# Norms by logarithm and exponential, both score halves behind the turns of q and k, and feed-forward input staged and normalised on ScalarE

**Trace summary.** The page is one execution under the profiler, slowest core; times in us unless marked ns, Lnnn a source line. Parts: engine busy times, 40 slices in busy tenths (PEclk is TensorE's granted clock), DMA queues, the critical chain, the costliest instruction groups (busy, mean ns, idle before and its releaser), DMA issues. The chain is left out here.

```text
span 4476.9 us, 99468 instructions
## 1 busy us (share of the span) xinstructions
PE 3652.9 (82%) x32450; PEld 2817.7 (63%) x32642; DVE 3835.1 (86%) x8839; ACT 2839.6 (63%) x5178; POOL 2175.2 (49%) x2780
## 2 busy tenths in 40 slices
PE   5775888888888888888888888888888888888886
PEld 3443666666666666666666666666666666666664
DVE  7996888888888888888888888888888888888886
ACT  4553666666666666666666666666666666666664
POOL 2332645545545545545554455554545455455452
PEclk8997999999999999999999999999999999999998
DMA  1001000000000000000000000000000000000000
GB/s 47 0 0 35 21 0 0 0 0 4 24 0 0 0 0 4 24 0 0 0 0 4 24 0 0 0 0 4 23 0 0 0 0 4 3 0 0 0 0 19
DMA packets 29050, 26.73 MB, mean 6 GB/s; under 512 B 8596, under 2 KB 26306, under 8 KB 27618
## 3 DMA queue, kind: packets, MB, share of 16 engines
q1 hardware_dynamic: 28898, 24.85, 2.2%
HBM read 22.75 MB, written 2.10 MB: 6 GB/s over the span
## 5 line engine op out<-in xcount | busy, mean ns | idle before, releaser
L1116 POOL TENSOR_TENSOR b_qk<-b_qk,b_other 128x512 f32<-128x512 f32 x768 | 967.3, 1281 | 866.4 <-DVE b_other L881 866.4
L1123 POOL TENSOR_TENSOR b_qk<-b_qk,b_inv 128x512 f32<-128x512 f32 x768 | 776.6, 1043 | 604.3 <-DVE b_inv L126 604.3
L1008 ACT ACTIVATE b_sq<-b_proj 128x512 f32<-128x512 f32 x768 | 457.4, 596 | 651.9 <-PE b_proj L1160 615.0
L1210 PE MATMUL b_mix<-b_y,b_wvo 128*128 128x128 f32 x6144 | 764.2, 283 | 77.8 <-ACT b_y L1026 77.8
L1210 PEld LDWEIGHTS b_mix<-b_y,b_wvo 128*128 128x128 f32 x6144 | 722.9, 196 | 129.2 <-ACT b_y L1026 123.1
L879 DVE TENSOR_TENSOR b_qk<-b_proj,b_table 128x512 f32<-128x512 f32 x768 | 525.4, 684 | 121.2 <-ACT b_sq L1008 119.3
L1019 ACT ACTIVATE b_kT<-b_turned 64x512 f32<-64x512 f32 x768 | 453.0, 590 | 258.3 <-PE b_turned L1169 253.8
L1158 PE MATMUL b_proj<-b_w_hi,b_x_hi 128*128 128x512 f32 x768 | 367.6, 479 | 252.1 <-DVE b_other L881 180.6
L881 DVE TENSOR_TENSOR b_other<-b_proj,b_table 128x512 f32<-128x512 f32 x768 | 523.3, 681 | 0.0
L884 DVE TENSOR_REDUCE b_ss<-b_sq 128x8 f32<-128x512 f32 x768 | 487.6, 677 | 0.0
L1199 PE MATMUL b_scores<-b_kT,b_qT 128*32 128x128 f32 x12288 | 415.1, 276 | 49.4 <-issue 49.4
(11 more groups left out here) (222 smaller groups left out, 6808.8 us busy)
## 6 DMA issues: line engine op xcount, KB each, us to landing
b_wqk<-in_Wqkv_dram SPq DMA_DIRECT2D x6, 1024.0 KB, 5.6
b_wvT<-in_WvT_dram SPq DMA_DIRECT2D x6, 512.0 KB, 7.8
b_wo<-in_Wo_dram SPq DMA_DIRECT2D x6, 512.0 KB, 9.6
a_xin<-in_xT_dram SPq DMA_DIRECT2D x1, 2048.0 KB, 7.8
a_xtok<-in_x_dram SPq DMA_DIRECT2D x8, 256.0 KB, 6.7
out_dram<-c_tok SPq DMA_DIRECT2D x8, 256.0 KB, 2.3
b_wqk<-in_W_dram SPq DMA_DIRECT2D x6, 341.0 KB, 3.0
b_qk_scale<-in_qk_scale_dram SPq DMA_DIRECT2D x6, 128.0 KB, 5.6
```

Source lines behind the costliest of these rows:

```text
L1008: act.activation(sq[:, j, :], proj[j % 2][:, :], ACT.Square).then_inc(squared.sem, 1)
L1116: pool.tensor_tensor(qk[:, i, j, :], qk[:, i, j, :], other[:, j, :], ALU.add).then_inc(rope_summed.sem, 1)
L1123: pool.tensor_tensor(x, x, inv[:, i, 8 * j:8 * j + 8].unsqueeze(2).to_broadcast([P, 8, DH]), ALU.mult).then_inc(normed.sem, 1)
L1210: mm = pe.matmul(mix[:, 0, 0:P], wvo[:, 2 * c + h, :], y[:, c, h, :], start=(h == 0 and c == 0), stop=(h == 1 and c == PAIRS - 1))
```

**Old kernel.**

- time, median of 3 runs: 4479.01 us (4477.56 to 4482.86)
- the profiled execution: 4478.67 us, span 4476.9 us
- TensorE (PE) busy: 3652.9 us, 82%
- VectorE (DVE) busy: 3835.1 us, 86%
- ScalarE (ACT) busy: 2839.6 us, 63%
- GpSimd (POOL) busy: 2175.2 us, 49%
- granted TensorE clock, mean: 0.967

**Computes.**

```python
def attn_layer(x, Wqkv, qs, ksc, Wo):       # 16 heads of 64
    q, k, v = split_heads(x @ Wqkv)
    q = l2norm(q) * qs
    k = l2norm(k) * ksc
    q = q * cos * scale + rotate_half(q) * sin * scale
    k = k * cos * inv + rotate_half(k) * sin * inv
    out = local_attention(q, k, v)          # windows of 32, each looks at itself and the one before
    return merge_heads(out) @ Wo

def ffn_layer(x, g, bln, W1, b1, W2, b2):   # 128 -> 2 * 341 -> 128
    mu = x.mean(-1, keepdims=True)
    var = ((x - mu) ** 2).mean(-1, keepdims=True)
    xn = (x - mu) / jnp.sqrt(var + 1e-05) * g + bln
    hg = xn @ W1 + b1
    a, gate = jnp.split(hg, 2, -1)
    return a * jax.nn.gelu(gate, approximate=False) @ W2 + b2

for i in range(6):
    x = attn_layer(shift_tokens(x), Wqkv[i], q_scale[i], k_scale[i], Wo[i]) + x
    x = ffn_layer(shift_tokens(x), ln_g[i], ln_b[i], W1[i], b1[i], W2[i], b2[i]) + x
```

**Patch.**

- q and k norms, and the layer norm's root: instead of the bit trick with three Newton steps on VectorE, ScalarE takes the logarithm and then exp(-0.5 log), and VectorE does one Newton step. In the feed-forward tile the four variances are columns 32 to 35 of the same operands. VectorE looks for the row maxima between the clamp and the Newton step.
- Both score halves come straight after the turns of q and k. The turns of q (0 and 1) come before projections 2 and 3; the turn of the keys and the window mixes come behind the scores. ScalarE's copies follow the new order.
- Feed-forward input is copied by ScalarE instead of VectorE, and normalised there as scale * x + shift; its two turns use the `turned` banks instead of a `proj` bank, and the first two chunks of the feed-forward product exchange their banks.
- The table set with logarithm and exponential is loaded ahead, once at the start and behind each set of Gelus.

```diff
@@ vector @@
-                    if prev and t == 2:
-                        wait(dve, attn_added, it * TILES - 1)
-                        for h in range(2):
-                            ...
-                            cp = dve.tensor_copy(xf[ch, :], at_slot(ch, before)[:, PAD - h:PAD - h + L])
-                        cp.then_inc(f_staged.sem, 1)
...
-                    if cur:
-                        tick(dve.tensor_scalar(ss[:, :], ss[:, :], 1e-24, None, ALU.max))
-                        lanes.append((tick, ss[:, :], inv[:, i, :], half[:, :]))
...
-                    if lanes:
-                        rsqrt(dve, lanes)
-                    if prev and t == 3:
-                        for k in range(TILES):
-                            st = dve.tensor_scalar(xn[:, k, :], xn[:, k, :], mv[:, k, 0:1], dev[:, k:k + 1], ALU.subtract, ALU.mult)
-                        st.then_inc(f_normed.sem, 1)
+                    if cur or prev and t == 3:
+                        x, y, h = ss[:, cols], inv[:, i, cols], half[:, cols]
+                        dve.tensor_scalar(x, x, 1e-24, None, ALU.max).then_inc(norm_step.sem, 1)
...
+                    if l1:
+                        for j in range(2):
+                            wait(dve, scored, n - 1, j)
+                            dve.tensor_reduce(half_heads(top, j), s3[j], AX.X, ALU.max).then_inc(top_found.sem, 1)
+                    if cur or prev and t == 3:
+                        wait(dve, rooted, round)
+                        dve.scalar_tensor_tensor(out=h, in0=y, scalar=-0.5, in1=y, op0=ALU.mult, op1=ALU.mult).then_inc(norm_step.sem, 1)
+                        wait(dve, norm_step, round, 1)
+                        dve.tensor_tensor(h, h, x, ALU.mult).then_inc(norm_step.sem, 1)
+                        wait(dve, norm_step, round, 2)
+                        dve.scalar_tensor_tensor(out=y, in0=h, scalar=1.5, in1=y, op0=ALU.add, op1=ALU.mult).then_inc(norm_step.sem, 1)
+                    if prev and t == 3:
+                        wait(dve, norm_step, round, 3)
+                        dve.scalar_tensor_tensor(out=shift[:, :], in0=mv[:, :, 0], scalar=-1.0, in1=inv[:, i, 32:],
+                                                 op0=ALU.mult, op1=ALU.mult).then_inc(f_norm_step.sem, 1)
@@ scalar @@
+            act.preload_act_table_set("natural_log_exp_and_others")
...
+                    if l1:
+                        place_qk(0)
+                        place_qk(1)
                     if cur and t < TILES - 1:
                         stage(t + 1)
                     if cur:
                         square(2)
                         square(3)
+                    if prev and t == 2:
+                        ...
+                            cp = act.activation(xf[ch, :], at_slot(ch, before)[:, PAD - h:PAD - h + L], ACT.Identity)
+                        cp.then_inc(f_staged.sem, 1)
...
                     if l1:
-                        place_qk(0)
-                        place_qk(1)
                         place_qk(2)
-                    if l2:
-                        place(0)
-                        place(1)
+                        place_qk(3)
+                    if cur or prev and t == 3:
+                        cols, round = norm_columns(prev, t, cur, n, it)
+                        wait(act, norm_step, round, 0)
+                        act.activation(log[:, cols], ss[:, cols], ACT.Ln).then_inc(logged.sem, 1)
+                        wait(act, logged, round)
+                        wait(act, normed, round - 2)
+                        act.activation(inv[:, i, cols], log[:, cols], ACT.Exp, scale=-0.5).then_inc(rooted.sem, 1)
                     if l1:
-                        place_qk(3)
                         ...
+                    if l2:
+                        place(0)
+                        place(1)
...
                     if l1:
                         for j in range(2):
                             wait(act, subtracted, n - 1, j)
                             act.activation(prob[:, 8 * j:8 * j + 8, :], prob[:, 8 * j:8 * j + 8, :], ACT.Exp).then_inc(exped.sem, 1)
                     if prev and t == 3:
+                        wait(act, f_norm_step, it - 1)
+                        for k in range(TILES):
+                            cp = act.activation(xn[:, k, :], xn[:, k, :], ACT.Identity, scale=inv[:, i, 32 + k:33 + k], bias=shift[:, k:k + 1])
+                        cp.then_inc(f_normed.sem, 1)
+                        wait(act, f_back, it - 1)
+                        for x in (xn_hi[:, :], xnT):
+                            act.activation(x, flat(turned[0]), ACT.Identity, scale=vec[:, LN_G:LN_G + 1],
+                                           bias=vec[:, LN_B:LN_B + 1]).then_inc(f_scaled.sem, 1)
+                    if prev and t == 3:
                         for c in range(len(CHUNKS)):
                             open_gate(c)
+                        act.preload_act_table_set("natural_log_exp_and_others")
@@ tensor @@
+                    if l1:
+                        turn_qk(0)
+                        turn_qk(1)
                     if cur:
                         project(2)
                         project(3)
                     if l1:
-                        turn_qk(0)
-                        turn_qk(1)
-                    if prev and t == 2:
-                        ...
+                        turn_qk(2)
+                        turn_qk(3)
+                        score(0)
+                        score(1)
                     if cur:
                         (turn of the keys)
-                    if l1:
-                        turn_qk(2)
-                        turn_qk(3)
                     if l2:
                         mix_windows(0)
-                    if l1:
-                        score(0)
+                    if prev and t == 2:
+                        ...
+                            mm = pe.transpose(turned[1][:, k, :], xf[:, P * k:P * k + P], ident[:, :])
                     if l2:
                         mix_windows(2)
-                    if l1:
-                        score(1)
-                    if l2:
                         map_heads(0)
-                        map_heads(1, range(PAIRS // 2))
+                        map_heads(1)
                     if prev and t == 3:
                         wait(pe, f_normed, it - 1)
                         ...
                         mm.then_inc(f_back.sem, 1)
-                    if l2:
-                        map_heads(1, range(PAIRS // 2, PAIRS))
-                    if prev and t == 3:
                         feed()
```

More of the change, by code:

```diff
@@ L696, in attention_layers @@
         qk, other = sb("qk", [P, 2, 4, 512]), sb("other", [P, 4, 512])
-        ss, inv, half = sb("ss", [P, 32]), sb("inv", [P, 2, 32]), sb("half", [P, 32])
+        ss, inv, half = sb("ss", [P, 32 + TILES]), sb("inv", [P, 2, 32 + TILES]), sb("half", [P, 32 + TILES])
+        log = sb("log", [P, 32 + TILES])
         qT, kT = sb("qT", [P, PAIRS, P]), sb("kT", [P, 2, PAIRS, 2, WIN + P])
@@ L708, in attention_layers @@
         pool_pause = sb("pool_pause", [P, 1])
-        var, dev, dev_half, pause = sb("var", [P, TILES]), sb("dev", [P, TILES]), sb("dev_half", [P, TILES]), sb("pause", [P, 1])
+        pause, shift = sb("pause", [P, 1]), sb("shift", [P, TILES])
         fixed_loaded, qkv_loaded, scale_loaded = event("fixed_loaded"), event("qkv_loaded"), event("scale_loaded")
@@ L724, in attention_layers @@
         squares_summed = event("squares_summed", 4)
-        norm_step = event("norm_step", RSQRT + 1)
+        norm_step = event("norm_step", 4)
+        logged, rooted = event("logged"), event("rooted")
         rope_summed, normed = event("rope_summed", 4), event("normed", 4)
@@ L738, in attention_layers @@
         f_staged, f_turned, f_copied = event("f_staged"), event("f_turned"), event("f_copied")
-        f_norm_step, f_normed = event("f_norm_step", 3 + RSQRT), event("f_normed")
+        f_norm_step, f_normed = event("f_norm_step", 4), event("f_normed")
         f_back, f_scaled = event("f_back"), event("f_scaled", 2)
@@ L748, in attention_layers @@
         flat = lambda x: x[:, :, :].rearrange("p c t -> p (c t)")
-        gate_in = [flat(turned[0]), proj[1][:, :], scores[:, 0, :]]
-        value_in = [flat(turned[1]), proj[0][:, :], scores[:, 1, :]]
+        gate_in = [proj[1][:, :], flat(turned[0]), scores[:, 0, :]]
+        value_in = [proj[0][:, :], flat(turned[1]), scores[:, 1, :]]
         def wait(engine, ev, rounds, part=None):
@@ L758, in lags, with norm_columns @@
             return new, (new or t < 1) and (prev or t >= 1), (new or t < 2) and (prev or t >= 2)
+        def norm_columns(prev, t, cur, n, it):
+            return slice(0 if cur else 32, 32 + TILES if prev and t == 3 else 32), n if cur else it * TILES
         def rounds(engine, body):
@@ L812, in _ @@
```

(75 more changed lines are left out.)

6 lines of the change are left out of this document (2 added, 4 removed).

**Outcome.** New time over old: 1.0417, so slower.

The changed kernel takes 4667.59 us (median of 4 runs, 4663.02 to 4668.81) against 4479.64 us: ratio 1.0417, 95% interval 1.0399 to 1.0435. It is 188 us slower. The predicted direction was right; the time lies above the stated range of 4400 to 4640 us.

A forecast was written before the change was run, and what follows sets the result against it. VectorE and TensorE were taken to share the limit in the attention layers. Tile terms of 1.1 + 1.1 + 0.4 + 0 = 2.6 us, taken as 1.8, times 48 gave about 80 us: 4560, predicted 4555 us, range 4400 to 4640.

The forecast's parts named there:

- the discount: Per sequence: the summed 2.6 us was taken as 1.8, since some copies will overlap.
- VectorE's saving would not come out as time: Attention tiles: exponentials stand behind the last y copies, so VectorE's freed time, about 1.9 us per tile, turns idle.
- The waits of TensorE grow from 1.7 to 3.0 us in an ordinary tile: Ordinary tile: TensorE waits for ScalarE's copies make 3.0 us against 1.7; the tile takes about 17.8 us, 1.1 more.
- The tile that stages feed-forward input takes 0.4 us more: The tile staging feed-forward input: reckoned at +0.4 us, with no working given.
- Feed-forward tile, net 0: Feed-forward tile: 4.17 us saved is lost to later exponentials, queued normalising and the feed; net 0.
- 2.6 us per sequence: Four tiles of a sequence: 1.1 + 1.1 + 0.4 + 0 = 2.6 us more, then taken as 1.8.
- The last roundings: Whole kernel: 1.8 us times 48 was put at about 80 us, giving 4560 us; 4555 was predicted.
- The other side: Early k copies and exponentials let VectorE set the pace; 192 tiles keep 0.6 us each, about 4360 us; faster 0.27.

**Why the time came out as it did, and where the prediction missed.**

The main cause is the new order of TensorE's work. It sends TensorE into waits for copies that ScalarE makes, with no other work between. In an ordinary tile the kernel before had 1.73 us of TensorE idle (0.43 + 0.23 + 0.54 + 0.25, below, and 0.28 ahead of the maps):

```profile
1277.16 0.50 PE L1158 MATMUL b_proj<-b_w_hi,b_x_hi 128*128 128x512 f32 x1 [0.43 <-DVE b_other L881]
...
1278.36 0.50 PE L1158 MATMUL b_proj<-b_w_hi,b_x_hi 128*128 128x512 f32 x1 [0.23 <-DVE b_other L881]
...
1280.74 0.65 PE L1270 MATMUL b_proj<-ident,b_doubled 128*128 128x128 f32 x4 [0.54 <-DVE b_other L881]
...
1283.59 1.08 PE L1199 MATMUL b_scores<-b_kT,b_qT 128*32 128x128 f32 x32 [0.25 <-issue]
```

The changed kernel has 3.25: 0.39 ahead of the turns of q, 1.43 ahead of the scores for the k copies, 0.68 ahead of the second window mix and 0.48 inside it for the y copies, 0.27 ahead of the maps. The difference of 1.52 us is the tile's: 16.74 to 18.25 us. With the old order put back and everything else of the change kept, except that VectorE's second row maximum went back with the scores, the kernel took 4388.8 us, 279 us less and 2.1% faster than the kernel before. With the new order kept, but the first mix placed into the wait for the k copies and its y copies ahead of the logarithm, it took 4265.0 us. So it is the unfilled waits that cost the time, and not that both score halves come early.

Averaged over the profiled executions, leaving out tiles at a change of layer, the four tiles of a sequence changed by +1.5, +1.5, +1.4 and -0.4 us. That is 4.0 us, near the 3.9 measured over all 48 sequences. The prediction had +1.1, +1.1, +0.4 and 0, less 0.8 for overlap. So of the 2.2 us that it lacked, 0.8 lie in the discount, 1.0 in the tile that stages feed-forward input and 0.8 in the two ordinary tiles; the feed-forward tile gave 0.4 back.

Point by point:

- *VectorE's saving would not come out as time, because the exponentials stand behind the last y copies.* Right for the changed kernel. VectorE's busy time fell by 549 us, and 440 us more idle stand ahead of the sums of the probabilities. With the bit trick put back into the new order, ordinary tiles took the same 18.3 and 18.4 us. The whole kernel took 4673.2 us, but that it came so close to 4667.6 is partly luck: the feed-forward tile took 0.88 us more (42 us in all), and the clock in tile 2 fell in 16 of 41 tiles instead of 40, which gave about as much back.
- *The waits of TensorE grow from 1.7 to 3.0 us in an ordinary tile, 1.1 more.* The mechanism and the places were right, the sum a little small: 3.25 us. The waits of 0.4 for the turns of q and 1.3 for the k copies came out at 0.39 and 1.43; 0.75 for the second mix was 1.16, and 0.55 for the maps 0.27. The prediction also lost 0.2 us on the way, since 3.0 less 1.7 is 1.3 and it put in 1.1. The tile took 1.5 us more.
- *The tile that stages feed-forward input takes 0.4 us more.* This is the term that failed; the prediction gave no working for it. The tile took 1.47 us more (19.66 to 21.13). The two copies that moved to ScalarE (1.26 us) stand ahead of the k copies, so TensorE waits 2.71 us, and behind that wait its granted clock falls to 0.50, which the prediction did not have. With these copies back on VectorE the tile took 18.31 us and the kernel 4550.9; with the same wait but no fall of the clock, the tile took 19.63 us. So the clock is 1.5 us of this tile, and it fell in 40 of 41 of them: about 70 us over 48 sequences. Not all of this is new loss. In the feed-forward tile the clock fell less often than before, 6 times in 40 instead of 23, and it costs 1.4 to 1.6 us there, so that about 25 us come back. The clock's own part of the 188 us is then about 45 us, an estimate from these counts.
- *Feed-forward tile, net 0.* Right at full clock: 27.88 to 27.81. VectorE is rid of 4.17 us there, but then idles 1.42 us for the exponentials, 1.92 for the normalised input, 1.79 and 0.45 for the Gelus and 1.46 for the last product, which makes 7.0 us, where only 1.63 stood before.
- *2.6 us per sequence, taken down to 1.8 since some copies will overlap.* This step failed as well. The measured 3.9 us are more than the full sum, so nothing of the sum was hidden. With the full sum the time would be 4480 + 48 x 2.6 = 4604 us, within the stated range and still 63 us short; the discount took another 38 us off. The last roundings went down too: 48 x 1.8 is 86 us and 4566, where 80 and 4560 were written and 4555 was forecast.
- *The other side, that VectorE sets the pace and the time is about 4360 us.* Not in this order. Nor did the work saved on VectorE hold up an ordinary tile in the old one: with the old order and the short root it took 17.10 us against 16.74 before. What was to be saved lay in the tile that stages feed-forward input (18.73 against 19.66 us) and in the feed-forward tile (26.8 against 27.88 or 29.24). With the old order the kernel took 4388.8 us for it, and with the new one and its waits filled 4265.0. Which part of the change brings that gain, the shorter root or the feed-forward work moved to ScalarE, no run separates.

The Trainium skill, page "ScalarE: Activation LUTs", section "Table sets: the hidden batching unit", says that one named set holds both the logarithm and the exponential, so that going from one to the other needs no load. The trace agrees: the attention part has 97 table loads of 1283 ns after (48 ahead of the Gelus, 48 behind them, one at the start) and as many before, and none stands between the logarithm and the exponential (0.23 us each, 0.26 apart).

**What to carry to other kernels.**

When the steps of an engine that works in program order are put in a new order, list for each step what it now waits for and what work stands between. A copy of 0.6 to 1.2 us on another engine is free only behind work of that length. Here one mix of 1.13 us moved into such a gap, together with the copies of its result on ScalarE, was worth 402 us. Time taken off a busy engine pays only if what it waits for next comes earlier too, so follow the freed time to the next wait before counting it. Look at what stands ahead of the awaited copy on the copying engine: work that nobody waits for yet belongs behind it. Here that was 0.98 us of staging, worth 104 us, of which about 65 are the waits themselves and the rest the clock. And where TensorE's clock falls, count how often it does before and after: a run in which the clock fell less often hid the 42 us that its longer root cost.

**What the hardware showed beyond that.**

- A wait of 2.71 us on TensorE was followed by a granted clock of 0.50 (1.2 GHz) in 40 of 41 tiles of the changed kernel and in 16 of 41 with the bit trick put back; a wait of 2.23 us, with the staging behind the k copies, in 12 of 41; the wait of 1.43 us of the ordinary tile t = 1 in none of 41. With the clock down, the stretch from the start of the scores to the key turn took 4.04 us instead of 2.65. The Trainium skill, page "TensorE: Matmul & The Clock Gate", section "Part 1: The HAM clock gate (the "warmup" mystery)", names half and full rate as the two states; the trace shows these two, 0.50 and 1.00, and 0.83 only in a stretch that holds the change. No run here shows what decides whether the clock falls behind one and the same wait.
- Some of VectorE's small operations took three to six times as long where they ran beside GpSimd's. The normalising in the kernel before takes 0.34 us per 128x128 tile at its fastest and 1.08 in the median, where the four of them (1243.37 to 1247.54) run beside the four norm multiplications of GpSimd (1243.41 to 1247.45):

```profile
L927 DVE TENSOR_SCALAR b_hid<-b_hid,b_mv,b_dev x192: 340/1078/1171, 576.5 to 4433.4; 128x128 f32<-128x128 f32 x192
```

  The line above is VectorE's operation (minimum, median, maximum in ns), the one below GpSimd's timeline.

```profile
1243.41 4.04 POOL L1123 TENSOR_TENSOR b_qk<-b_qk,b_inv 128x512 f32<-128x512 f32 x4 [4.87 <-DVE b_inv L126]
```

  In the last feed-forward tile GpSimd has nothing to do between 4420 and 4440 us, and all four together take 1.11 us:

```profile
4432.64 1.11 DVE L927 TENSOR_SCALAR b_hid<-b_hid,b_mv,b_dev 128x128 f32<-128x128 f32 x4
```

  With the staging moved behind the k copies, GpSimd's later additions fell on the Newton step: its second operation (median over all tiles, first fence) took 1186 ns, against 192 ns in the changed kernel (second fence). That the engines hinder each other there is read from these coincidences; it was not tried by itself.

```profile
L918 DVE TENSOR_TENSOR b_half<-b_half,b_ss x193: 163/1186/1197, 447.9 to 4516.2; 128x32 f32<-128x32 f32 x145, 128x36 f32<-128x36 f32 x47, 128x4 f32<-128x4 f32 x1
```

```profile
L918 DVE TENSOR_TENSOR b_half<-b_half,b_ss x193: 162/192/197, 449.3 to 4621.1; 128x32 f32<-128x32 f32 x145, 128x36 f32<-128x36 f32 x47, 128x4 f32<-128x4 f32 x1
```
